# Gate logits made beside the output projection of each batch, from rows kept in SBUF

### What is the reference?

```python
# attention: queries' residual stream x, keys from the normalised x and the context
x = x + _L0_xattn_ref(ctx_1024, _layernorm(x), ...)      # ... ends in  out @ Wout
# the expert layer reads the normalised result
z = _layernorm(x, axis=-1)
gate_logits  = jnp.einsum('btd,de->bte', z, Wg) + bg
gate_scores  = jax.nn.softmax(gate_logits, axis=-1)
top1_idx     = jnp.argmax(gate_scores, axis=-1)
top1_mask    = jax.nn.one_hot(top1_idx, 8)
top1_weight  = jnp.sum(gate_scores * top1_mask, axis=-1, keepdims=True)
h = silu(jnp.einsum('btd,edh->bteh', z, W1) + b1)
o = jnp.einsum('bteh,ehd->bted', h, W2) + b2
x = x + jnp.sum(o * top1_mask[..., None], axis=2) * top1_weight
```

### Which lines change?

The rows x2 of a batch stay in SBUF (`x2_keep`) and their statistics are aggregated at once. `put_out` gets two more kinds of chunk in the alternating `aux` banks: "xt" turns the normalised rows of tile t-2 (2 float32 transposes), "gate" makes the logits of tile t-3 (2 float32 matmuls with 8 columns). So a batch has 11 steps in place of 8, each engine keeping one fixed order. ACT takes a square root per tile. The expert block no longer loads x2 as a whole, and begins with the routing; 6 in place of 8 weight halves are handled before the first token tile, and b2 is loaded at the start.

```diff
+def output_chunks(b):
+
+    steps = []
+    for t in range(NT + 3):
+        step = [("out", b, t)] if t < NT else []
+        step += [("xt", b, t - 2)] if 0 <= t - 2 < NT else []
+        step += [("gate", b, t - 3)] if t >= 3 else []
+        steps.append(step)
+    return steps
...
+            for step in output_chunks(outputs_behind(h)):
+                yield from step
...
-        x2_tile = [sb(f"x2_tile{i}", [P, D], F32) for i in range(2)]
+        x2_keep = sb("x2_keep", [P, NT, D], F32)
+        x2_stats = sb("x2_stats", [P, NT, STATS], F32)
+        x2_std = sb("x2_std", [P, TT], F32)
+        g_rows = [sb(f"g_rows{i}", [P, D], F32) for i in range(2)]
+        g_cols = [sb(f"g_cols{i}", [P, KD, P], F32) for i in range(2)]
...
+            sp.dma_start(gate.wg[:, :, :], gate.Wg.rearrange("(k p) e -> p k e", p=P)).then_inc(gate_loaded, 16)
+            sp.dma_start(gate.bg_all[:, :], gate.bg.rearrange("(o e) -> o e", o=1).to_broadcast([P, E]))\
+                .then_inc(gate_loaded, 16)
...
+            def deviation(b, t):
+
+                n = b * NT + t
+                act.wait_ge(x2_aggregated, n + 1)
+                nc.scalar.activation(x2_std[:, n:n + 1], gate.mean_var[:, n, 1:2], ACT.Sqrt, bias=eps_col[:, :])\
+                    .then_inc(x2_std_ready, 1)
+
             def put_out(b):
-                for t in range(NT):
-                    act.wait_ge(att_turned, b * NT + t + 1)
-                    act.sem_inc(act_turns, 1)
-                    nc.scalar.activation(att_cols[0][t % 2][:, :, :].rearrange("p k t -> p (k t)"), acc[:, :],
-                                         ACT.Copy).then_inc(att_high, 1)
+                for t in range(NT + 2):
+                    if t < NT:
+                        act.wait_ge(att_turned, b * NT + t + 1)
+                        act.sem_inc(act_turns, 1)
+                        nc.scalar.activation(att_cols[0][t % 2][:, :, :].rearrange("p k t -> p (k t)"), acc[:, :],
+                                             ACT.Copy).then_inc(att_high, 1)
+                    if t >= 2:
+                        deviation(b, t - 2)
...
+                elif kind == "xt":
+                    dve.wait_ge(aux_full, number + 1)
+                    nc.vector.tensor_copy(g_cols[chunk[2] % 2][:, :, :].rearrange("p k t -> p (k t)"), bank[:, 0:D])\
+                        .then_inc(aux_done, 1)
+                elif kind == "gate":
+                    dve.wait_ge(aux_full, number + 1)
+                    nc.vector.tensor_tensor(out=gate.logits[:, g * NT + chunk[2], :], in0=bank[:, 0:E],
+                                            in1=gate.bg_all[:, :], op=ALU.add).then_inc(aux_done, 1)
+                else:
+                    t = chunk[2]
+                    dve.wait_ge(aux_full, number + 1)
+                    dve.wait_ge(res_loaded[t % 2], 16 * (g * (NT // 2) + t // 2 + 1))
+
+                    at_least(dve, x2_stored[t % 2], 16 * g * (NT // 2))
+                    nc.vector.tensor_tensor(out=x2_keep[:, t, :], in0=bank[:, 0:D], in1=x_res[t % 2][:, :],
+                                            op=ALU.add).then_inc(aux_done, 1)
+                    dve.wait_ge(aux_done, number + 1)
+                    nc.vector.bn_stats(x2_stats[:, t, :], x2_keep[:, t, :]).then_inc(x2_step, 1)
+                    dve.wait_ge(x2_step, g * NT + t + 1)
+                    nc.vector.bn_aggr(gate.mean_var[:, g * NT + t, :], x2_stats[:, t, :]).then_inc(x2_aggregated, 1)
+
+            def inverse(b, t):
+
+                n = b * NT + t
+                dve.wait_ge(x2_std_ready, n + 1)
+                nc.vector.reciprocal(gate.rstd[:, n:n + 1], x2_std[:, n:n + 1]).then_inc(x2_rstd_ready, 1)
+
+            def normalise_rows(b, t):
+                n = b * NT + t
+                dve.wait_ge(x2_rstd_ready, n + 1)
+                nc.vector.tensor_scalar(g_rows[t % 2][:, :], x2_keep[:, t, :], gate.mean_var[:, n, 0:1],
+                                        gate.rstd[:, n:n + 1], ALU.subtract, ALU.mult).then_inc(g_rows_ready, 1)
...
-                def add_residual(t):
-                    chunk = ("out", b, t)
-                    dve.wait_ge(aux_full, NUMBER[chunk] + 1)
-                    dve.wait_ge(res_loaded[t % 2], 16 * (b * (NT // 2) + t // 2 + 1))
-                    if t >= 2:
-                        dve.wait_ge(x2_stored[t % 2], 16 * (b * (NT // 2) + t // 2))
-                    nc.vector.tensor_tensor(out=x2_tile[t % 2][:, :], in0=bank_of(chunk)[:, 0:D], in1=x_res[t % 2][:, :],
-                                            op=ALU.add).then_inc(aux_done, 1)
-                    dve.wait_ge(aux_done, NUMBER[chunk] + 1)
-                    nc.vector.bn_stats(x2_stats[:, b * NT + t, :], x2_tile[t % 2][:, :])
-
-                for t in range(NT):
-                    dve.wait_ge(att_high, b * NT + t + 1)
-                    nc.vector.tensor_tensor(out=att_cols[1][t % 2][:, :, :].rearrange("p k t -> p (k t)"),
-                                            in0=acc[:, :],
-                                            in1=att_cols[0][t % 2][:, :, :].rearrange("p k t -> p (k t)"),
-                                            op=ALU.subtract).then_inc(att_low, 1)
+                steps = output_chunks(b)
+                for t in range(len(steps) + 1):
+                    if t < NT:
+                        dve.wait_ge(att_high, b * NT + t + 1)
+                        nc.vector.tensor_tensor(out=att_cols[1][t % 2][:, :, :].rearrange("p k t -> p (k t)"),
+                                                in0=acc[:, :],
+                                                in1=att_cols[0][t % 2][:, :, :].rearrange("p k t -> p (k t)"),
+                                                op=ALU.subtract).then_inc(att_low, 1)
                     if t >= 1:
-                        add_residual(t - 1)
-                add_residual(NT - 1)
-                for i in range(2):
-                    dve.wait_ge(x2_stored[i], 16 * (b + 1) * (NT // 2))
-                    dve.sem_inc(dve_turns, 1)
-
+                        for chunk in steps[t - 1]:
+                            consume(chunk)
+                    if 0 <= t - 2 < NT:
+                        inverse(b, t - 2)
+                        normalise_rows(b, t - 2)
...
+                elif kind == "xt":
+                    pe.wait_ge(g_rows_ready, g * NT + chunk[2] + 1)
+                    for k in range(KD):
+                        last = nc.tensor.transpose(bank[:, k * P:k * P + P], g_rows[chunk[2] % 2][:, k * P:k * P + P],
+                                                   ident[:, :])
+                elif kind == "gate":
+                    pe.wait_ge(aux_done, NUMBER["xt", g, chunk[2]] + 1)
+                    last = summed(bank[:, 0:E], [(g_cols[chunk[2] % 2][:, k, :], gate.wg[:, k, :]) for k in range(KD)])
+                elif kind == "out":
+                    t = chunk[2]
+                    pe.wait_ge(att_low, g * NT + t + 1)
+                    pairs = []
+                    for k in range(INNER // P):
+                        lhs = [a[t % 2][:, k, :] for a in att_cols]
+                        rhs = [w[:, k, :] for w in wo]
+                        pairs += [(lhs[0], rhs[0]), (lhs[0], rhs[1]), (lhs[1], rhs[0])]
+                    last = summed(bank[:, 0:D], pairs)
...
-            def project(b, t):
-                chunk = ("out", b, t)
-                pe.wait_ge(att_low, b * NT + t + 1)
-                pe.wait_ge(aux_done, NUMBER[chunk] - 1)
-                pairs = []
-                for k in range(INNER // P):
-                    lhs = [a[t % 2][:, k, :] for a in att_cols]
-                    rhs = [w[:, k, :] for w in wo]
-                    pairs += [(lhs[0], rhs[0]), (lhs[0], rhs[1]), (lhs[1], rhs[0])]
-                summed(bank_of(chunk)[:, 0:D], pairs).then_inc(aux_full, 1)
-
             def put_out(b):
                 pe.wait_ge(w_low, 4)
                 pe.wait_ge(rows_taken, 2 * H * (b + 1))
                 turn_tile(b, 0)
-                for t in range(NT):
+                for t, step in enumerate(output_chunks(b)):
                     if t + 1 < NT:
                         turn_tile(b, t + 1)
-                    project(b, t)
+                    for chunk in step:
+                        produce(chunk)
...
-        EARLY = 8
+        EARLY = 6
...
-            for b in range(B):
-                sp.dma_start(x2_all[:, b * NT:b * NT + NT, :], x2_tiles[b]).then_inc(x2_loaded[b], 16)
             sp.dma_start(b1_rows[:, :], b1.rearrange("e (k p) -> (e k) p", p=P)).then_inc(small_loaded, 16)
-            sp.dma_start(wg[:, :, :], Wg.rearrange("(k p) e -> p k e", p=P)).then_inc(small_loaded, 16)
-            sp.dma_start(bg_all[:, :], bg.rearrange("(o e) -> o e", o=1).to_broadcast([P, E])).then_inc(small_loaded, 16)
+            sp.dma_start(b2_all[:, :, :].rearrange("p e d -> p (e d)"),
```

(187 more changed lines are left out.)

### What did one profiled run look like?

The page is one execution under the profiler, slowest core; times in us unless marked ns, Lnnn a source line. Parts: engine busy times, 40 slices in busy tenths (PEclk is TensorE's granted clock), DMA queues, the critical chain, the costliest instruction groups (busy, mean ns, idle before and its releaser), DMA issues. The chain is left out here.

```text
span 2263.9 us, 63565 instructions
## 1 busy us (share of the span) xinstructions
PE 2065.2 (91%) x25812; PEld 1424.2 (63%) x25812; DVE 1573.2 (69%) x2969; ACT 1492.2 (66%) x1815; POOL 1384.3 (61%) x759
## 2 busy tenths in 40 slices
PE   2799999999999999999999999999999975589997
PEld 2266666667666666676666666766666665567775
DVE  7677787775787777767777776677777733564443
ACT  5277777774777777747777776577777834275554
POOL 2177777772777777727777775477777725153332
PEclk9699999999999999999999999999999985799999
DMA  4112111111111111111111111111111216141110
GB/s 160 32 32 43 37 33 33 40 37 52 38 33 33 43 34 36 37 49 33 39 37 38 33 33 41 50 37 38 33 33 43 65 33 197 55 144 34 37 39 23
DMA packets 94609, 108.43 MB, mean 48 GB/s; under 512 B 38242, under 2 KB 64534, under 8 KB 94198
## 3 DMA queue, kind: packets, MB, share of 16 engines
q1 hardware_dynamic: 90581, 95.05, 17.0%
q0 software_dynamic: 3744, 9.31, 1.3%
HBM read 40.39 MB, written 9.31 MB: 22 GB/s over the span
## 5 line engine op out<-in xcount | busy, mean ns | idle before, releaser
L455 POOL TENSOR_TENSOR probs_split<-probs,probs_split 128x1024 f16<-128x1024 f32 x576 | 1222.0, 2131 | 551.2 <-ACT probs_split L532 545.2
L525 ACT ACTIVATE probs<-score 128x1024 f32<-128x1024 f32 (+1 forms) x640 | 656.4, 1026 | 397.5 <-PE score L768 390.9
L657 DVE TENSOR_REDUCE max_parts<-aux 128x1 f32<-128x512 f32 x1024 | 683.0, 688 | 101.1 <-PE aux L768 88.7
L532 ACT ACTIVATE probs_split<-score 128x1024 f16<-128x1024 f32 (+1 forms) x640 | 653.0, 1020 | 0.0
L845 PE MATMUL acc<-values,probs_split 128*128 128x65 f16 x5120 | 554.0, 193 | 4.5 <-POOL probs_split L455 4.3
L849 PE MATMUL acc<-values,probs_split 128*128 128x64 f16 x4608 | 519.2, 194 | 0.0
L850 PE MATMUL acc<-values,probs_split 128*128 128x65 f16 x4608 | 517.1, 192 | 0.0
L845 PEld LDWEIGHTS acc<-values,probs_split 128*128 128x128 f16 x5120 | 463.5, 97 | 59.4 <-POOL probs_split L455 7.2
L768 PE MATMUL aux<-k_high,q_both 128*128 128x512 f16 (+1 forms) x1536 | 462.2, 335 | 35.7 <-DVE values L653 17.5
L768 PE MATMUL score<-q_both,k_high 128*128 128x512 f16 (+1 forms) x1280 | 485.8, 380 | 3.7 <-ACT probs_split L532 2.3
L768 PE MATMUL score<-q_max,k_low 65*128 65x512 f16 (+1 forms) x1280 | 488.6, 382 | 0.0
(11 more groups left out here) (171 smaller groups left out, 2383.6 us busy)
## 6 DMA issues: line engine op xcount, KB each, us to landing
k_high<-raw SPq DMA_DIRECT2D x128, 147.2 KB, 2.5
q_both<-raw SPq DMA_DIRECT2D x128, 128.0 KB, 2.4
zx_high<-in_L_ffn_W SPq DMA_DIRECT2D x16, 1024.0 KB, 5.3
k_low<-raw SPq DMA_DIRECT2D x64, 147.2 KB, 2.4
q_max<-raw SPq DMA_DIRECT2D x64, 128.0 KB, 2.4
att_rows<-in_x SPq DMA_DIRECT2D x4, 1024.0 KB, 8.0
x_res<-in_x SPq DMA_DIRECT2D x32, 128.0 KB, 2.2
x<-x_tile SPq DMA_DIRECT2D x32, 128.0 KB, 1.7
```

What stands on the lines that cost most here:

```text
L455: nc.gpsimd.tensor_tensor(out=low[0:r, :], in0=prob(h, j)[0:r, :], in1=high[0:r, :], op=ALU.subtract)\
L525: nc.scalar.activation(prob(h, j)[0:r, :], score[j % 2][0:r, :], ACT.Exp, scale=SCALE)\
L532: nc.scalar.activation(halves(h, j)[0][0:r, :], score[j % 2][0:r, :], ACT.Exp, scale=SCALE)\
L657: nc.vector.tensor_reduce(max_parts[g % 2][:, t, c:c + 1], bank[:, :], AX.X, ALU.max)\
```

### How long did it take before?

| what | us |
|---|---|
| time, median of 3 runs (lowest, highest) | 2271.29 (2262.73, 2271.71) |
| the profiled execution's own time, its span | 2265.58, 2263.9 |
| PE, DVE, ACT, POOL busy in the span | 2065.2, 1573.2, 1492.2, 1384.3 |
| start of the expert block (its first instructions) | 1866.97 |
| last projection's residual add (L713) starts | 1864.36 |

### What did the forecast say?

Both ends of the moved work were taken to lie on the path: about 53 us gained in the expert block, 43 us paid in attention over four batches, net 10 us less, so 2261 us, range 2247 to 2275 us.

### Faster or slower?

New time over old: 1.0052, so slower.

| | before | after |
|---|---|---|
| time, median of 6 runs each, us | 2267.84 (2262.49 to 2271.71) | 2278.74 (2276.53 to 2282.67) |
| ratio after to before | | 1.0052, 95% interval 1.0034 to 1.0071 |
| profiled execution: its time, its span | 2265.58, 2263.9 | 2282.67, 2280.9 |

What follows compares the result with a forecast made beforehand.

Steps and rivals of the forecast that it cites:

- given back 53: Expert block up to the first gather: the gather at some 36 us instead of 90.6, a gain of about 53 us.
- the routing takes 27.3 us: Expert block: the routing takes 27.3 us up to the first gather, a length read from the kernel before.
- the splits at 35 us: Expert block: POOL has split 6 weight halves, 4.0 us each through two buffers, about 35 us into the block.
- the 5.5 us assumed: Start of the expert block: routing waits only for the transpose of b1, so starts about 5.5 us in.
- Two more weight halves between the tiles: Expert block after the first gather: two more weight halves between the token tiles cost about 1 us.
- The gate's wait for its bank: Projection steps with a gate: the gate waits for DVE's residual add; 1.15 us for each of five, 6 us per batch.
- The gate's cost of 0.24 us: Projection steps: two gate matmuls add 0.24 us of PE work, taken from 1.95 us for 16.
- 0.25 + 0.42 us: Projection steps: the residual add starts 0.25 us after the projection and takes 0.42 us, PE idle meanwhile.
- The drained tail: Batch ends: add to gate runs twice over, about 5.4 us before the next head; three batches at 11.4 us in all.
- The last batch at 9 us: End of the last batch: the change costs 9 us there, as its old wait for the store falls away.
- the way to the slower side: Batch ends: halved PE clock and exposed table loads, 5 us more per batch; gather at 42 us; 2283 us; slower over 0.5%: 0.11.

### Why was the prediction wrong?

The kernel had been forecast at 2261 us (2247 to 2275), 10 us faster; it took 2278.7 us, 11 us slower than the 2267.8 measured beside it.

**Main cause.** On the pair of profiled executions the forecast was -10 us and the outcome +17.0. More than half of the gap, 15.6 us, is the expert block up to its first gather; the slow restart of attention behind three batch ends is 6.0 us, and a lengthening of single heads 6.6 us. Moving the gate into the batch ends put 55.0 us onto attention's path (the expert block starts at 1921.99 instead of 1866.97), and the expert block gave back only 38.0 us of it (358.9 us instead of 396.9). It should have given back 53. What ate the rest is that GpSimd's weight splits and VectorE's routing now run at the same time and exclude one another. The routing is the chain of short VectorE instructions that sorts the tokens; a split is GpSimd's subtraction that makes the low half of half an expert's weights. Six routing instructions that take 0.16 to 0.43 us alone took 3.27 to 4.27 us, each held up by one of the six splits of 4.1 us. Their excess adds up to 21.4 us, which is all of what the routing grew by (48.7 us against 27.3, from its first instruction to the first gather). With four of the six splits replaced by plain zeroing, and all transfers and ScalarE's part of the weights left in place, the first gather came at 40.5 us and the kernel took 2269.1 us, level with the kernel before (2268.8 us beside it); with eight splits in place of six it took 2287.1 us.

**The step that failed** was the sentence that the routing takes 27.3 us, with the splits counted beside it as another engine's work. The forecast had the routing done 33 us into the block and the splits at 35 us, took the larger, and got 36 for the first gather. The splits were indeed done at 33.9 us, and the routing began at 2.8 us, earlier than the 5.5 us assumed, but it took 48.7 us. The 27.3 us had been read from a stretch in which GpSimd did nothing: the row of the first gather in the trace before shows 31.27 us of idle time on GpSimd. The first gather came at 51.5 us. The page "SBUF — State Buffer" of the Trainium skill, section "Who interferes with whom", states that a VectorE instruction with two SBUF inputs contends with a GpSimd instruction that reads SBUF and not with one that only writes it, that copies and casts can take the shared ports as well, and that whoever comes second blocks fully. The traces agree on each point: a two-input tensor_tensor waited under a split (3.94 us instead of 0.43), another that started under a memset did not (0.48 us, its usual length), a cast waited under a memset (1.15 us instead of 0.18), and the waits end with GpSimd's instruction.

**Two more weight halves between the tiles: about 1 us.** Right, 307.4 us from the first gather to the end against 306.4. But there was no room behind it. With four early halves instead of six the routing was 7.2 us shorter and the total stayed at 2279.1 us, since TensorE then waited twice, 3.4 us each, for weights at the fifth and the ninth tile. Holding two splits back until the gathers had been issued brought the gather to 36.8 us, and 2277.8 us in all. So splits beside the routing cost time there, and splits taken out of it come too late: neither four, six nor eight early halves brought the routing's gain.

**The gate's wait for its bank, five times 1.15 us per batch.** The size was right: a step takes 4.67 us instead of 3.55. That is in part luck, as two of its parts were misread in opposite directions. The gate's cost of 0.24 us was an eighth of the 1.95 us of 16 records, but these 16 records are eight matmuls, so two cost 0.49 us; in the changed kernel they took 0.51 to 0.61 us. The wait was counted as 0.25 + 0.42 us, but the 0.25 us is VectorE's own idle time ahead of the residual add. That add follows TensorE at once: in the trace before it starts at 1847.51, 0.04 us behind the end of this group of matmuls:

```profile
1844.69 2.78 PE L768 MATMUL aux<-wo,att_cols 128*128 128x256 f16 x24
```

TensorE's idle time ahead of the gate was 0.30 us. With TensorE's order changed so that the wait is filled, a step took 4.30 us, and the kernel 2277.2 us.

**The drained tail.** TensorE comes back 11.0 us later behind the second batch (45.80 us after the last attention rows of that batch, against 34.77), where 11.4 us had been forecast; over the three batches it is 33.9 us against 34.2. What was left out of the sum came behind it: the granted clock was 0.51 over the next 5.5 us, because TensorE had been busy for only 3.54 of the 5.90 us before. In each of the three batches the next head took about 2.0 us longer for it. I had this as the way to the slower side, at 5 us a batch together with exposed loads of ScalarE's function tables, and had not put it into the likeliest case. With six matmuls whose result nobody reads in each of the three tail steps the clock stayed at 1.00, the three restarts took 6.7 us less, and the kernel took 2270.9 us, 7.8 us less than the change alone and level with the kernel before (2270.5 us beside it), although its batch ends hold more work. The table loads did not matter: they stayed and the time went.

**The last batch at 9 us.** It was 8.2 us.

**A part that nobody forecast.** Nine heads in the middle of attention took 0.3 to 1.2 us longer; all heads away from the batch ends together took 6.6 us more. TensorE waits for the small transfer of the row maxima, over the whole kernel 9.6 us in nine waits where the kernel before had 0.8 us in three. In one such head two packets of the instruction queues lay within the 2.5 us of the transfer:

```profile
q8 instruction: 1, 0.02, 2.4%
q14 instruction: 1, 0.01, 1.1%
q1 hardware_dynamic: 14, 0.00, 0.5%
```

and 14 of the transfer's pieces were seen; in the head before, without a wait, there were 16 and no instruction packet. It is no chance of one execution: the runs that changed only the number or order of the weight splits have the same heads lengthened (at most one of the nine missing), 4.5 to 7.0 us in all. With the filled tail there were four such heads, two of them new, and 3.5 us in all. This fits instruction fetches that fall on other heads once the batch ends have more instructions, but no run isolated it; it stays open.

### What carries over to other kernels?

A duration read from a stretch holds only for the neighbours it had there: before putting two engines' work side by side, look at what the other engine did in the rows you read, above all for VectorE and GpSimd. Work moved into a drained spot between two dense stretches costs its latency chain plus TensorE's clock at the restart; matmuls without a use, put into the gaps, took 6.7 us off three restarts here. And a stretch shortened ahead of a supply (the weights) is worth only as much as the supply's slack.

### What was not expected of the hardware?

- A copy of 128x8 elements took 3.83 us instead of 0.17 us: it is held for as long as GpSimd's 128x2048 subtraction runs. What is held differs between a reading and a writing GpSimd instruction: a tensor_tensor took 3.94 us instead of 0.43 beside the subtraction, and another kept its 0.48 us beside a memset, which did hold a copy and a cast.
- GpSimd can lose as well: one split that came 0.23 us behind the start of a VectorE tensor_tensor of 1.46 us took 5.14 us instead of 4.06 us.
- Adding 18 matmuls whose result is thrown away to each batch end made the changed kernel 7.8 us faster.
